# Layer 0's attention: when a tile's second queries are asked for, and where MLP weights are unpacked

**Profile.** The page is one execution under the profiler, slowest core; times in us unless marked ns, Lnnn a source line. Parts: engine busy times, 40 slices in busy tenths (PEclk is TensorE's granted clock), DMA queues, the critical chain, the costliest instruction groups (busy, mean ns, idle before and its releaser), DMA issues. The chain is left out here.

```text
span 2518.9 us, 44454 instructions
## 1 busy us (share of the span) xinstructions
PE 1992.9 (79%) x17023; PEld 1258.3 (50%) x17023; DVE 1798.4 (71%) x3212; ACT 1234.2 (49%) x1819; POOL 908.3 (36%) x768
## 2 busy tenths in 40 slices
PE   2579898888887788877756999965698999997777
PEld 1456676665665566665543555533233555542233
DVE  7478888787787777776655777749686655567783
ACT  1166676666665566554542443441144555454345
POOL 5352423433433435566542000052774000025651
PEclk9899999999999999998887999986599999998898
DMA  4189999999988789887647000011712644632331
GB/s 166 34 156 173 181 168 176 178 167 162 167 148 147 145 151 169 153 155 131 126 88 245 16 0 0 0 46 72 193 42 66 148 123 123 160 86 75 89 93 34
DMA packets 760352, 299.43 MB, mean 119 GB/s; under 512 B 689330, under 2 KB 744422, under 8 KB 758490
## 3 DMA queue, kind: packets, MB, share of 16 engines
q1 hardware_dynamic: 747866, 271.56, 53.7%
q0 software_dynamic: 12288, 25.21, 3.4%
HBM read 82.51 MB, written 46.33 MB: 51 GB/s over the span
## 5 line engine op out<-in xcount | busy, mean ns | idle before, releaser
L1541 DVE TENSOR_REDUCE s_pmax<-s_MX 128x1 f32<-128x512 f32 (+3 forms) x640 | 365.3, 606 | 182.9 <-PE s_MX L1322 87.7
L1471 ACT ACTIVATE s_PT<-s_ST 128x1024 f32<-128x1024 f32 (+3 forms) x320 | 278.8, 895 | 363.0 <-PE s_ST L1344 203.9
L675 ACT ACTIVATE a_probs<-a_S,a_negmax 128x1024 f32<-128x1024 f32 (+7 forms) x384 | 330.9, 865 | 213.6 <-DVE a_negmax L615 120.2
L553 PE MATMUL a_S<-k_part,acc 128*128 128x512 f16 (+3 forms) x1920 | 413.3, 359 | 21.3 <-POOLq L505 10.4
L628 DVE TENSOR_TENSOR a_rows<-a_probs,a_rows 128x1024 f16<-128x1024 f32 (+7 forms) x384 | 418.2, 1115 | 12.8 <-ACT a_rows L684 12.8
L571 PE MATMUL a_O<-v_part,x 128*128 128x129 f16 x4359 | 291.4, 226 | 137.9 <-DVE a_orow L635 119.1
L571 PEld LDWEIGHTS a_O<-v_part,x 128*128 128x128 f16 x4359 | 263.8, 101 | 172.7 <-DVE a_orow L635 157.8
L613 DVE TENSOR_REDUCE a_piecemax<-a_S 128x1 f32<-128x1024 f32 (+7 forms) x256 | 251.7, 983 | 118.3 <-PE a_S L553 116.5
L684 ACT CAST a_rows<-a_probs 128x1024 f16<-128x1024 f32 (+7 forms) x384 | 293.8, 790 | 52.6 <-DMA x<-a_rows 33.5
L1322 PE MATMUL s_MX<-s_ks,s_qs 102*128 102x512 bf16 (+3 forms) x640 | 227.9, 376 | 99.2 <-DVE s_pmax L1541 78.4
L498 POOL TENSOR_TENSOR a_qraw<-a_qraw,a_cos 128x512 f32<-128x512 f32 x64 | 89.1, 1392 | 601.6 <-DMA a_qswap<-a_qraw 569.6
(11 more groups left out here) (198 smaller groups left out, 3106.3 us busy)
## 6 DMA issues: line engine op xcount, KB each, us to landing
a_qswap<-a_qraw SPq DMA_DIRECT2D x64, 256.0 KB, 3.9
xe<-zeros SPq DMA_DIRECT2D x8, 1024.0 KB, 17.3
s_rows<-xe SPq DMA_DIRECT2D x32, 256.0 KB, 3.1
ye<-s_res SPq DMA_DIRECT2D x32, 256.0 KB, 2.2
s_qs<-qd SPq DMA_DIRECT2D x96, 64.0 KB
s_wg<-in_gate SPq DMA_DIRECT2D x32, 192.0 KB, 3.3
s_wu<-in_up SPq DMA_DIRECT2D x32, 192.0 KB, 3.8
s_wd<-in_down SPq DMA_DIRECT2D x32, 192.0 KB, 4.0
```

The lines of the kernel that those rows point to most:

```text
L553: ins = pe.matmul(S[n % NS][:, k0 - p0:k1 - p0], qT[i % 2][a][:, P * h:P * (h + 1)], mem.kT[b][:, k0:k1], start=(m == 0), stop=(m == len(H ...
L675: act.activation(probs[:, n % NP, 0:p1 - p0], S[USE["piece", (u, p)] % NS][:, 0:p1 - p0], ACT.Exp, bias=negmax[:, u % 4:u % 4 + 1]).then_i ...
L1471: act.activation(PT[:, u % 2, 2 * pr:2 * pr + 2, q0:CH], ST[pr][:, :, q0:CH], ACT.Exp).then_inc(s["exp_done"], 1)
L1541: ins = v.tensor_reduce(pmax[:, j % 2, hd, tt, r:r + 1], MX[n % 2][:, 0:w], AX.X, ALU.max)
```

**Timings so far.**

| what | before |
|---|---|
| median of three runs | 2524.62 us (2517.54 to 2528.17) |
| profiled execution, its time | 2520.69 us |
| its span | 2518.9 us |
| TensorE busy | 1992.9 us, 79% |
| VectorE busy | 1798.4 us, 71% |
| ScalarE busy | 1234.2 us, 49% |
| GpSimd busy | 908.3 us, 36% |

**Computes.**

```python
q = (xn @ Wq).reshape(b, n, h, dh).transpose(0, 2, 1, 3)     # h = 16, dh = 128, n = 2048
k, v = kv[..., :dh], kv[..., dh:]
q = q * cos + _rotate_half(q) * sin
k = k * cos + _rotate_half(k) * sin
sim = jnp.einsum('bhid,bjd->bhij', q * scale, k)             # then causal mask, softmax
out = jnp.einsum('bhij,bjd->bhid', attn, v)                  # then @ Wo
...
idx = jnp.stack([W_packed & 15, W_packed >> 4 & 15], axis=-1).reshape(N, -1)
vals = NVFP4_LUT[idx].reshape(N, K // block, block) * scales[:, :, None]
```

**Change tried.** The second ask of a tile stands after its eighth head and not its sixth. Two blocks are loaded, prepared and unpacked in each of the first eight tiles, one after each half's rotations, and none in the last eight; a block's two `fields` calls stand three and five heads after its load.

```diff
-        ASK = {(i - 1) * HEADS + 6 * half: (i, half) for i in range(1, NT) for half in range(2)}
-        FIELDS = {b * HEADS + 10 + 2 * a: 2 * b + a for b in range(NBLK) for a in range(2)}
+        ASK = {(i - 1) * HEADS + 8 * half: (i, half) for i in range(1, NT) for half in range(2)}
+        FIELDS = {b * HEADS // 2 + 3 + 2 * a: 2 * b + a for b in range(NBLK) for a in range(2)}
...
-                if k < len(UNITS) and UNITS[k][1] == 4 and UNITS[k][0] > 0:
-                    load_block(UNITS[k][0])
+                if k % (HEADS // 2) == 0 and 1 <= k // (HEADS // 2) < NBLK:
+                    load_block(k // (HEADS // 2))
...
             for i in range(NT):
-                if i + 1 < NT:
-                    for r in range(4):
-                        rotate(i + 1, r)
-                unpack(i)
+                for half in range(2):
+                    if i + 1 < NT:
+                        for r in range(2 * half, 2 * half + 2):
+                            rotate(i + 1, r)
+                    if 2 * i + half < NBLK:
+                        unpack(2 * i + half)
```

**Effect.** The kernel now needs 0.56% more time.

The changed kernel takes 2537.12 us (median of seven runs, 2532.54 to 2544.42) against 2524.62 us (the median of seven runs too): a ratio of 1.0056, with a 95% interval of 1.0037 to 1.0074. It is slower by half a per cent; 2512 us were forecast, between 2494 and 2534.

The account below looks back on a forecast made before the run. In the short tiles, from 880 us on, the order of steps was taken to bound the kernel more than one engine. Sum: 25 + 33 us saved, 23 + 2 + 20 paid, 13 gained: 2512 us, between 2494 and 2534.

Parts of the forecast that it names:

- The later ask in the long tiles: Long tiles: no term for the ask's move; it was counted only in the short tiles, from 880 us on.
- The fields' return in the early tiles: First eight tiles: sixteen unpackings enter, two thirds coming back as 23 us paid, with 2 us for transfers into busy queues.
- The fields leaving the late tiles: Late tiles: VectorE's three operations hold up the next reciprocal 2.3 us each; sixteen of them leave, 33 us saved.
- ScalarE's wait for the rotation: Short tiles: nearly all of ScalarE's 30.9 us wait for GpSimd's rotation of the first queries goes, 25 us counted as time.
- The new wait of the rope load: Twelfth head, six tiles: sync engine's load waits for the rotation, holding transposes some 9 us; about 5 hidden, 20 us paid.

**Why the prediction was wrong.**

The measured outcome has one main cause, the move of a tile's second ask from the sixth head to the eighth. With that ask put back and the unpacking moved alone the kernel took 2505.7 us, with the ask moved alone 2549.4 us, with both 2537.1 us, and before 2524.6 us: the move of the ask cost 31.5 us beside the moved unpacking, which by itself is a gain. The ask loses in two places: in the long tiles (the first eight, over 1024 keys) through VectorE's field calls, which prepare the bit fields of a weight block, and in the short tiles through the rope load, the sync engine's load of cosines and sines. Mending either one turns the change to a gain: with the field calls moved out of GpSimd's rotation it took 2508.5 us, and with the rope load three heads later 2513.2 us.

- **The later ask in the long tiles: the step that failed.** The prediction took the ask's move to matter in the short tiles alone, and so had no term for it in the long ones. There it puts GpSimd's rotation of the second half, and the unpacking behind it, onto the heads at which VectorE prepares the bit fields, and an operation of 0.35 us took up to 1.4 us. With the unpacking moved, GpSimd held none of the 14 field calls in the second halves of seven long tiles while the ask stood after the sixth head, and 13 of them with the ask after the eighth: VectorE's field operations took 17.1 us more, and the seven tiles 15.0 us more (685.1 to 700.0 us). The ask moved alone cost 22.9 us there (667.9 to 690.8 us), and with its field calls moved behind the rotation the same tiles took 643.2 us. The hint had been in the trace of before: the field operation that the prediction read at 1.31 us ran beside the rotation's last step. Its 2.3 us a call were the price of a held call; a call alone takes 1.07 us of VectorE.
- **The fields' return in the early tiles.** The prediction charged 23 us for VectorE's field calls and 2 us for transfers. With the unpacking moved alone, the ninth tile began 22.3 us later (924.33 against 902.08 us): the sum was of the right size, if not its parts. With the fields left out of the changed kernel seven long tiles still took 9.3 us more than before, which points to more than 2 us for the block's loads or GpSimd's part; which of them it is stays open.
- **The fields leaving the late tiles.** 33 us were forecast, though sixteen calls of 2.3 us make 37. With the unpacking moved alone, the stretch from the beginning of the ninth tile to that of the fifteenth fell from 351.1 to 322.2 us, by 28.8 us, and the one up to the attention's last store by 33.6 us. The size was right, the working not quite.
- **ScalarE's wait for the rotation.** The copy of the second queries no longer waits for GpSimd, as forecast: 30.9 us became 5.2 us. That was priced at 25 us of time, and the runs bear out less. With the unpacking moved and the rope load out of the way, the stretch from the ninth tile to the fifteenth was 16.8 us shorter with the later ask (322.2 to 305.4 us). But of these two kernels the first also had the rope load at its old place, and its sync engine waited 20.7 us for that copy ahead of its transposes, where the kernel before waited 0.9 us, so the 16.8 us are not that wait's price alone.
- **The new wait of the rope load.** It was forecast as a hold of some 9 us in each of six tiles, of which the lag of four or five heads between a head's transposes and their use would hide 5; 20 us in all were put down, though six times 4 make 24. It came in six tiles, 40.8 us in all, 6.8 us each. With the load three heads later the wait fell to 0.7 us and the stretch from the ninth tile to the fifteenth by 30.2 us. So the lag hid about a quarter of the hold, and not over half.

The miss is as large in the short tiles as in the long ones. In the long tiles 39.5 us were lost, where 25 us were forecast; in the short ones 24.7 us were gained, where the forecast's terms make 38. The first half of the miss is mostly the term that was left out; the second is the rope load's hold, by 10 us, and the worth of ScalarE's wait. A part of the long tiles' loss isn't VectorE's own time: over seven of them VectorE was busy 28.8 us longer, while TensorE took 18.0 us longer for the same matmuls at a granted clock of 0.96 and not 0.98, which no term of the prediction held.

**What to carry to other kernels.**

When a step moves in the order of work, list what every other engine does at the place it moves to, and which later instruction of an in-order queue waits for its end; here the move by two heads cost more through two such neighbours, VectorE's field calls and the sync engine's rope load, than the wait that it removed was worth. Price an operation from instances that ran alone and from instances that ran beside the other engine, and ask which kind the new place makes. Don't count on a lag of several heads to cover a held transpose: here it hid about a quarter of 40.8 us.

**What the runs showed of the hardware.**

VectorE's 16-bit operations on SBUF did not run slower beside GpSimd's, they waited: 0.35 us alone, and beside GpSimd's work until 0.21 or 0.22 us after the end of its current operation, whatever that one's length. In the seven long tiles of the changed kernel 54 of 84 field operations started during an operation of GpSimd, and 51 of them ended so. The other three started within 0.01 us of GpSimd's operation and ran in 0.35 us; then GpSimd's took 0.21 us longer than alone (0.82 for 0.61 us, 0.72 for 0.50 us). The Trainium skill's page "SBUF — State Buffer", section "🔬 SBUF: two separate sides", says that between an operation of GpSimd and one of VectorE that needs the port pair they share (in a two-port performance mode, or with two inputs in SBUF against an operation of GpSimd that reads SBUF), the one that starts first holds the pair for the whole instruction and the other one blocks; the trace agrees, with 1.42 us for an operation of 0.35 us whose start fell 0.79 us into an operation of GpSimd of 1.99 us.

The delays then came back larger than VectorE's own time: with the ask moved alone, putting the field calls clear of the rotation made VectorE busy 24.1 us less (552.6 to 528.5 us) over the seven tiles, and these were 47.6 us shorter, TensorE's granted clock there being 0.99 and not 0.96. The runs do not show what made the difference.
